# Column pieces for denominators and state in a linear-attention and feed-forward block

## The edit

The denominators become four pieces of 32 output columns, one per tile, with the tile's 128 tokens as the moving side (headsel8 repeats the head selector); VectorE inverts a 128 x 128 result in place of 128 x 64. ScalarE's widening and TensorE's transposes go: one set of eight 32-row pieces with the constant headrow widens the inverse into the unused last quarter of each score bank, and ScalarE copies it from there. Its place moves into the next pass of the loop. The state is built in pieces of 32 columns, eight per group, and from group 1 on in bank_b instead of bank_a; VectorE spreads them over the mask in two operations instead of one, and the state's products in the numerators are four pieces each. The scaling of the fc1 weights moves from VectorE to GpSimd, half of vpad1's clearing goes to ScalarE and half to GpSimd, GpSimd's causal masks come after the first group's norm, and the two bias rows are made later. The order of the first two groups and of the last outputs changes.

```diff
+        def state_part(G, b):
+            bank = bank_a if G == 0 else bank_b
+            return bank[:, 2 * D + b * JH * DH:2 * D + (b + 1) * JH * DH]
...
+            def setup_w1():
+                pool.wait_ge(q1_here, 32)
+                nc.gpsimd.tensor_scalar(w1[:], q1_sb[:], -128.0, 1.0, ALU.add, ALU.mult).then_inc(w1_step, 1)
+                pool.wait_ge(w1_step, 1)
+                nc.gpsimd.tensor_tensor(w1[:], w1[:], s1_row[:], ALU.mult).then_inc(w1_step, 1)
+                pool.wait_ge(w1_step, 2)
+                pool.wait_ge(cols_ready, 1)
+                nc.gpsimd.tensor_scalar(w1g[:], w1[:], cols[:, 3:4], 1.0, ALU.mult, ALU.mult).then_inc(w1g_ready, 1)
...
             scale_x(0)
+            masks()
             scale_x(1)
+            nc.gpsimd.memset(vpad[1][:, JH * STEP // 2:], 0.0).then_inc(zeros1_ready, 1)
+            setup_w1()
...
-            def widen_rden(G):
-                act.wait_ge(rden_ready, G + 1)
-                once(act, rdT_in_psum, G - 1)
-                nc.scalar.activation(rden_wide[:].rearrange("p t (h e) -> p (t h) e", e=DH),
-                                     rden[:, :, None].to_broadcast([P, TILES * H, DH]),
-                                     ACT.Copy).then_inc(rden_wide_ready, 1)
             def rdT_out(G):
                 act.wait_ge(rdT_in_psum, G + 1)
+                act.wait_ge(sm_ready, 4 if G == 0 else 4 * G + 2)
                 once(act, oT_ready, G - 2)
-                nc.scalar.activation(rdT[G % 2][:], bank_c[:], ACT.Copy).then_inc(rdT_ready, 1)
+                nc.scalar.activation(rdT[G % 2][:].rearrange("p (c q) -> p c q", q=P),
+                                     bank_s[:].rearrange("p (c j) q -> p c j q", c=TILES)[:, :, JH - 1, :],
+                                     ACT.Copy).then_inc(rdT_ready, 1)
...
-            act.wait_ge(rows_in_psum, 1)
-            nc.scalar.activation(boc_row[:], bank_s[:, 8, :], ACT.Copy)
-            nc.scalar.activation(b2h_row[:], bank_s[:, 9, :], ACT.Copy, scale=0.5).then_inc(rows_ready, 1)
+            nc.scalar.activation(vpad[1][:, 0:JH * STEP // 2], ones[:, 0:1].to_broadcast([P, JH * STEP // 2]), ACT.Copy,
+                                 scale=0.0).then_inc(zeros1_ready, 1)
...
             k_out(0)
+            act.wait_ge(headrow_in_psum, 1)
+            nc.scalar.activation(headrow[:], bank_s[:, 8, :], ACT.Copy, scale=0.5).then_inc(headrow_ready, 1)
...
             q_out(1)
+            act.wait_ge(rows_in_psum, 1)
+            nc.scalar.activation(boc_row[:], bank_o[:, tile(0)], ACT.Copy)
+            nc.scalar.activation(b2h_row[:], bank_o[:, tile(1)], ACT.Copy, scale=0.5).then_inc(rows_ready, 1)
...
             v_out(1)
-            widen_rden(0)
-            rdT_out(0)
-            setup_w2()
...
             nc.scalar.activation(w1c[:], bank_b[:], ACT.Copy).then_inc(w1c_ready, 1)
-            widen_rden(1)
+            rdT_out(0)
+            normalise_x(2)
             ktok_out(1)
-            rdT_out(1)
-            normalise_x(2)
+            setup_w2()
...
                     normalise_x(n + 1)
+                    rdT_out(n)
                 xT_out(n + 1)
+                if n == 1:
+                    rdT_out(n)
                 k_out(n + 1)
-                if n >= 2:
-                    normalise_t(n - 1)
+                normalise_t(n - 1)
...
                 v_out(n + 1)
-                if n == 1:
-                    normalise_t(n - 1)
                 hT_out(n - 1)
-                qm_out(n + 1, 0, 0)
+                for j in range(2 if n == 1 else 1):
+                    qm_out(n + 1, j, 0)
...
                     squares_u(n - 2)
-                widen_rden(n + 1)
                 silu(n - 1, 2)
-                rdT_out(n + 1)
...
                     use_exp()
+            rdT_out(LAST)
...
             def invert_den(G):
                 dve.wait_ge(den_in_psum, G + 1)
-                once(dve, rden_wide_ready, G - 1)
-                nc.vector.reciprocal(rden[:], bank_c[:, 0:TILES * H]).then_inc(rden_ready, 1)
+                once(dve, rdT_in_psum, G - 1)
+                nc.vector.reciprocal(rden[:], bank_c[:, 0:P]).then_inc(rden_ready, 1)
             def state_out(G):
...
                 fourth(dve, num_in_psum, G - 2, 3)
-                nc.vector.tensor_tensor(state[G % 2][:], bank_a[:, 2 * D:4 * D].rearrange("p (b f) -> p b f", b=2),
-                                        blockdiag[:, None, :].to_broadcast([P, 2, D]), ALU.mult).then_inc(state_ready, 1)
+                for b in range(2):
+                    last = nc.vector.tensor_tensor(state[G % 2][:, b, :].rearrange("p (g f) -> p g f", g=QUADS),
+                                                   state_part(G, b)[:, None, :].to_broadcast([P, QUADS, JH * DH]),
+                                                   blockdiag[:].rearrange("p (g f) -> p g f", g=QUADS), ALU.mult)
+                last.then_inc(state_ready, 1)
...
-            nc.vector.memset(vpad[1][:], 0.0).then_inc(zeros_ready, 1)
...
-            setup_w1()
             normalise_x(1)
-            setup_w1g()
...
             phi_k(0)
-            spread_q(0, 1)
+            spread_q(0, 1, 1)
...
             mask_scores(0, 1)
-            invert_den(0)
-            state_out(0)
...
             phi_q(1)
+            state_out(0)
+            invert_den(0)
...
             cumulate_k(1)
+            mask_scores(0, 3)
             stats_x(2)
-            mask_scores(0, 3)
+            invert_den(1)
+            scale_o(0)
+            mask_scores(1, 0)
             setup_b1()
-            invert_den(1)
-            mask_scores(1, 0)
-            scale_o(0)
             attention_out(0)
+            stats_a(0)
             state_out(1)
+            mask_scores(1, 1)
+            first_residual(0)
...
                     stats_a(n - 1)
-                mask_scores(n, 1)
-                if n == 1:
-                    stats_a(n - 1)
-                if n >= 2:
+                    mask_scores(n, 1)
...
                 mask_scores(n, 2)
-                if n == 1:
-                    first_residual(n - 1)
...
                 mask_scores(n, 3)
-                spread_q(n + 1, 0)
+                spread_q(n + 1, 2 if n == 1 else 1, 0)
...
             second_residual(LAST - 1)
-            last_output(LAST - 1)
...
             second_residual(LAST + 1)
+            last_output(LAST - 1)
...
                 elif G == 1:
-                    pe.wait_ge(rdT_ready, 1)
+                    pe.wait_ge(rden_ready, 1)
...
                 for c in range(TILES):
-                    last = nc.tensor.matmul(bank_c[:, c * H:(c + 1) * H], qkcum[:, tile(c)], headsel[:],
-                                            start=True, stop=True)
+                    last = nc.tensor.matmul(bank_c[32 * c:32 * c + 32, 0:P], headsel8[:, 0:2, :].rearrange("p d h -> p (d h)"),
+                                            qkcum[:, tile(c)], start=True, stop=True)
                 last.then_inc(den_in_psum, 1)
-            def transpose_rden(G):
-                pe.wait_ge(rden_wide_ready, G + 1)
-                for c in range(TILES):
-                    last = nc.tensor.matmul(bank_c[:, tile(c)], rden_wide[:, c, :], ident[:],
-                                            start=True, stop=True, is_transpose=True)
+            def widen_rden(G):
+                pe.wait_ge(rden_ready, G + 1)
+                if G == 0:
+                    pe.wait_ge(headrow_ready, 1)
+                pe.wait_ge(sm_ready, 3 if G == 0 else 4 * G + 1)
+                banks = bank_s[:].rearrange("p (g j) q -> p g (j q)", g=QUADS)
+                for h in range(2):
+                    for c in range(TILES):
+                        rows = slice(32 * c, 32 * c + 32)
+                        last = nc.tensor.matmul(banks[h * HP:(h + 1) * HP, c, BLOCKS * HP:], headrow[rows, h * HP:(h + 1) * HP],
+                                                rden[rows, :], start=True, stop=True, tile_position=(32 * c, h * HP))
...
             def transpose_k(G):
...
                 if G == 1:
-                    pe.wait_ge(state_ready, 1)
+                    pe.wait_ge(w1c_ready, 1)
+                fourth(pe, act_ready, G - 2, 3)
                 for b in range(2):
-                    v_rows = stagger(vpad[G % 2][:], 0, JH)[:, :, 2 * QUADS * b:2 * QUADS * b + QUADS, :]
-                    last = nc.tensor.matmul(bank_a[:, tile(2 + b)], ktok[:, b, :],
-                                            v_rows.rearrange("p j g e -> p g j e"), start=True, stop=True)
+                    for g in range(QUADS):
+                        quad = slice(JH * DH * g, JH * DH * (g + 1))
+                        last = nc.tensor.matmul(state_part(G, b)[quad, :], ktok[:, b, quad],
+                                                stagger(vpad[G % 2][:], 0, JH)[:, :, 2 * QUADS * b + g, :],
+                                                start=True, stop=True)
...
             def scores(G, c):
...
```

(98 more changed lines are left out.)

## The program it belongs to

```python
x = x + LN(attention(LN(x)))      # causal linear attention, 16 heads of 8
x = x + LN(ffn(LN(x)))            # quantized weights, 128 -> 512 -> 128
# attention, per head, in chunks of C = 128 tokens (2 per sequence)
q, k = elu(x@Wq.T+bq)+1, elu(x@Wk.T+bk)+1
v = x@Wv.T+bv
num = tril(q k^T) v + q S
den = sum(q * (cumsum(k) + z))    # S, z: sums over the chunks before
out = (num / den) @ Wo.T + bo     # then S += k^T v, z += sum(k)
# ffn, inside: its own layer norm with gamma, beta, and a residual
w1, w2 = (q1-128)*s1, (q2-128)*s2
y = x + 0.5 * (silu(h @ w1 + b1) @ w2 + b2)
```

## The kernel as it stood

| what | value |
|---|---|
| median of the runs | 209.55 us |
| the profiled execution's own time | 209.48 us |
| its span in the profile | 207.8 us |
| TensorE (PE) busy | 188.1 us, 91% |
| VectorE (DVE) busy | 158.2 us, 76% |
| ScalarE (ACT) busy | 129.6 us, 62% |
| GpSimd (POOL) busy | 116.0 us, 56% |
| chain that ended last | PE 42%, ACT 21%, DVE 17%, issue 10%, POOL 7% |

### One profiled run, no edit

One profiled execution on the slowest core, in us unless ns is written; L12 is line 12 of the kernel. 1 busy time (PEld: TensorE's weight loads), 2 busy tenths in 40 slices (PEclk: granted clock), 3 DMA queues, 4 the chain that ended last, 5 costly groups with the idle time before them and its releaser, 6 DMA issues.

```text
span 207.8 us, 7974 instructions
## 1 busy us (share of the span) xinstructions
PE 188.1 (91%) x3320; PEld 136.5 (66%) x3320; DVE 158.2 (76%) x382; ACT 129.6 (62%) x306; POOL 116.0 (56%) x210
## 2 busy tenths in 40 slices
PE   5779999868999999999999999999999999998970
PEld 4635777644687657966687667765786658765870
DVE  6789896996698877978697959887797857958132
ACT  3568596377472996379664987199636961335740
POOL 7330550259154288348855487438935684586853
PEclk9999999997999999999999999999999999999998
DMA  4891000000000001000010001000010001000102
GB/s 133 199 277 52 3 6 3 3 0 3 0 5 3 3 0 55 3 3 2 3 54 3 0 3 55 0 3 3 13 42 5 3 3 50 5 3 3 50 9 92
DMA packets 8073, 6.01 MB, mean 29 GB/s; under 512 B 347, under 2 KB 7014, under 8 KB 8038
## 3 DMA queue, kind: packets, MB, share of 16 engines
q1 hardware_dynamic: 8016, 5.51, 9.6%
q10 hardware_dynamic: 22, 0.01, 0.0%
HBM read 3.41 MB, written 2.10 MB: 27 GB/s over the span
## 4 chain that ended last, share of the span: by engine, by line
PE 42%; ACT 21%; DVE 17%; issue 10%; POOL 7%; POOLq 0%; DVEq 0%; ACTq 0%
PE bank_a L1123 10%; PE bank_b L1111 4%; DVE sm L722 4%; ACT sq_scrap L585 4%; PE bank_c L1080 3%; ACT z L563 3%; PE bank_c L948 3%; PE bank_s L1038 3%; PE bank_o L1065 3%; PE bank_s L1032 3%; PE bank_o L1060 2%; PE bank_a L1007 2%; PE bank_c L984 2%; ACT hT L569 2%; PE bank_a L1111 2%
## 5 line engine op out<-in xcount | busy, mean ns | idle before, releaser
L722 DVE TENSOR_TENSOR sm<-bank_s,causal 128x1536 f32<-128x1536 f32 x32 | 55.9, 1747 | 6.6 <-PE bank_s L1038 6.6
L1123 PE MATMUL bank_a<-w2c,act_h 128*128 128x128 f32 x224 | 28.6, 281 | 0.8 <-ACT act_h L577 0.8
L1123 PEld LDWEIGHTS bank_a<-w2c,act_h 128*128 128x128 f32 x224 | 26.1, 191 | 4.8 <-DVE state L770 1.9
L421 POOL TENSOR_TENSOR qkcum<-qT,kcum 128x512 f32<-128x512 f32 x8 | 10.2, 1281 | 30.1 <-issue 17.8
L1038 PE MATMUL bank_s<-qm,kT 32*64 32x256 f32 x512 | 20.4, 374 | 0.0
L1065 PE MATMUL bank_o<-sm,vpad 128*32 128x64 f32 x1024 | 20.2, 219 | 0.0
L408 POOL TENSOR_SCALAR tr<-t,r_t,nb_t 128x128 f32<-128x128 f32 x32 | 17.4, 556 | 0.4 <-POOL nb_t L401 0.2
L1111 PE MATMUL bank_a<-hT,w1c 128*128 128x512 f32 x28 | 16.0, 656 | 1.7 <-ACT hT L569 1.7
L506 ACT ACTIVATE xnT<-bank_b 128x512 f32<-128x512 f32 x7 | 4.2, 597 | 21.3 <-PE bank_b L940 21.3
L577 ACT ACTIVATE act_h<-bank_b,b1c 128x512 f32<-128x512 f32 (+1 forms) x16 | 10.5, 659 | 11.0 <-PE bank_b L1111 11.0
L1111 PE MATMUL bank_b<-hT,w1c 128*128 128x512 f32 (+1 forms) x32 | 17.1, 618 | 0.0
(11 more groups left out here) (147 smaller groups left out, 459.6 us busy)
## 6 DMA issues: line engine op xcount, KB each, us to landing
y<-o_sb SPq DMA_DIRECT2D x7, 256.0 KB, 2.3
x_all<-L_attn_x SPq DMA_DIRECT2D x3, 256.0 KB, 2.8
q_sb<-L_ffn_fc_q SPq DMA_DIRECT2D x2, 256.0 KB, 4.6
s_row<-L_ffn_fc_scales SPq DMA_DIRECT2D x2, 256.0 KB, 7.2
y<-o_sb SPq DMA_DIRECT2D x2, 128.0 KB, 1.8
w_raw<-L_attn_Wk SPq DMA_DIRECT2D x1, 64.0 KB, 2.4
w_raw<-L_attn_Wq SPq DMA_DIRECT2D x1, 64.0 KB, 2.4
w_raw<-L_attn_Wv SPq DMA_DIRECT2D x1, 64.0 KB, 2.2
```

Of the source, the lines that this page charges most:

```text
L421: nc.gpsimd.tensor_tensor(qkcum[:], qT[G % 2][:], kcum[:], ALU.mult).then_inc(qkcum_ready, 1)
L722: nc.vector.tensor_tensor(sm[c % 2][:].rearrange("p g b q -> p g (b q)"), bank_s[:].rearrange("p (g j) q -> p g (j q)", g=QUADS)[:, :, 0:B ...
L1123: last = nc.tensor.matmul(fc2_bank(U)[:, tile(c)], act_h[:, i, tile(c)], w2c[:, i, :], start=i == 0, stop=i == FB - 1)
```

## Measured

Change in run time: -5.8%.

The kernel after took 197.72 us (median of 4 runs, 197.08 to 198.01) against 209.42 us before: a ratio of 0.9425, 95% interval 0.937 to 0.948. The profiled execution took 198.01 us with a span of 196.3 us, against 207.8 us before.

What follows compares the result with a forecast made beforehand. TensorE was taken to bind the steady passes, idle about half a microsecond of some 22.8 us; 209.5 less 8 for the passes and 1.8 for the start gave about 199.8 us, range 195.5 to 205.

Steps and rivals of the forecast that it cites:

- 1.3 us of TensorE in a pass: Steady passes: shorter denominators, widening and state save TensorE about 1.3 us in each of seven passes, 9 us.
- ScalarE's widening, 0.53 us on the chain, is gone: Steady passes: ScalarE's widening goes, fc1 follows sooner, and so most of TensorE's saving can be taken.
- VectorE takes one of nine microseconds back: Steady passes: longer inversion and split state masking keep VectorE busy about 20 of 21.5 us; 8 of 9 us counted.
- 1.5 to 2 us off the start: Start: without vpad1's clearing, weight scaling on VectorE and early causal masks, the loads bound it; 1.5 to 2 us off.
- The order of the outputs counted as nothing: End of the kernel: the new order of the outputs was counted as nothing.
- The order of the first two groups counted as nothing: First two groups: their new order was counted as nothing.
- The other side: Every pass: longer inversion 0.5 us, new wait 1 us, pieces not overlapping; about 213 us; chance of slower 0.05.

## Review

### Why the prediction was right

The time was forecast as 199.8 us, 195.5 to 205, and came out at 197.7 us. The main cause was named and is shown: the small products hold TensorE for less time in each steady pass. With the denominators put back alone the kernel took 205.1 us, with the state put back alone 200.0 us, with both 206.3 us and a pass of exactly the old 22.8 us, against 197.7 us and 21.3 us. So 8.6 to 9.6 of the 11.7 us are these two parts, and the denominators are three quarters of that.

**1.3 us of TensorE in a pass.** Measured: 1.47 us. The denominators were to save 0.6 us on TensorE, at 0.27 us for their eight pieces. They hold it for 0.36 us in place of 0.89, and the fc1 product ahead of them holds it 0.09 us longer, so it is 0.44 us. The widening was to save 0.35 us and was undersized. That came from 0.66 us, the duration of the transposes, less 0.27 us for the pieces, and the pieces did hold TensorE for 0.27 us. But the transposes held it for 0.49 us, and TensorE had stood idle for 0.28 us before them. From the start of the fc1 product ahead of them to the numerators the kernel before took 1.90 us, the kernel after 1.06 us and the pieces' 0.27, so 0.57 us went. Putting the denominators and the widening back made the pass 1.09 us longer. The state was to save 0.35 us and saved 0.38, all in its building.

**ScalarE's widening, 0.53 us on the chain, is gone.** Right as a wait, not as work. With a copy of the same shape put back at the same place, which nobody waits for, the kernel took 197.6 us and its pass stayed at 21.34 us. What the widening cost was TensorE's wait for it, 0.28 us a pass, not its 0.53 us; this is read from the trace, since no run shortened the widening alone.

**VectorE takes one of nine microseconds back.** It did not. The inversion did grow, from 0.556 to 0.953 us. But VectorE was busy for 18.7 us of a 21.3 us pass, not for 20, and the pass did not feel it: TensorE was busy for 21.1 us. By the profiled spans the two parts gave 8.9 us, 7.4 us of it in the five passes between the output projections of groups 1 and 6 and 1.7 us ahead of them, where 9 us had been added up from seven passes and 8 us counted.

**1.5 to 2 us off the start.** Wrong in its last step: that only the loads would bound the start once VectorE no longer cleared vpad1 or scaled the weights. It held for the first statistics, which started 1.5 us sooner and waited for the load of x, and the first transposes were still 1.2 us ahead. But the work that left VectorE went to GpSimd and slowed VectorE from there: beside GpSimd's product of weights and scales VectorE's qT took 1.76 us where before it took 0.68. The first scores started at 15.89 us, against 15.96. With that GpSimd work moved behind its first product, and nothing else changed, they started at 13.99 us (0.2 us of this is an earlier load of x) and the kernel took 195.9 us. The slow operation moved along with it.

The Trainium skill, SBUF — State Buffer, section "SBUF: two separate sides", says that VectorE and GpSimd share a pair of ports under an exclusive lock, and that a VectorE operation with two SBUF inputs meets it only against a GpSimd operation that reads SBUF. By that rule qT, which reads q_exp and q_lin and started 0.16 us behind GpSimd's product, stands until that product is done. The trace nearly agrees: the product ended at 13.50 us, and qT at 14.04 us, 0.54 us later, which is a little less than the 0.68 us that qT takes alone.

**The order of the outputs counted as nothing.** Wrong, and it helped to make up for the start. With VectorE's old order of the last outputs put back the kernel took 198.9 us, so this swap of one line is worth 1.2 us.

**The order of the first two groups counted as nothing.** This stays open. Up to group 1's output projection the kernel with both parts put back was 1.35 us ahead of the kernel before (56.12 against 57.47 us). Of this 0.5 us stood at its first scores already, and there x's load had landed 0.4 us sooner than in the kernel after. In both kernels the clock fell once on the way, at different places. The fall made the way from fc1's first product to that projection 8.93 us in the kernel before, where a later pass took 7.76 us, so it cost 1.2 us; the early fall in the kernel after cost 0.55 us. If it cost the same with both parts put back, 0.6 us of the 1.35 us are the place of the fall, which is an estimate, and little is left for the order and the moved setup. No run told these apart.

**The other side**, a longer inversion and a new wait for a later mask in every pass, up to 213 us, did not come about in the steady passes. The new wait shows once, for the last group: TensorE stood 0.59 us for the copy to rdT ahead of the scores at 166.84 us.

So the total was right to 2.1 us, in part by luck. By the profiled spans, 11.5 us went: 8.9 us by the two parts, where 8 was forecast; 1.3 us behind group 6's projection by the outputs' order, where nothing was; and 1.35 us ahead of group 1's projection, where 1.8 us was forecast for a reason that gave next to nothing by the first scores.

### What to carry to other kernels

Where TensorE is full, cut what its small products hold it for: 16 output columns on a full array cost 0.89 us a group, the same sums as 32-column pieces side by side 0.36. Price a row of pieces with what stands ahead of it too: the change of shape cost 0.1 us here, and the state's pieces in the numerators won nothing by it. Price a product by the time from its start to the next one's start, and count the idle time ahead of it: the transposes showed as 0.66 us, but they held TensorE for 0.49 us behind 0.28 us of waiting.

Work moved from VectorE to GpSimd is not gone from VectorE. Look at what VectorE does in that stretch. An operation on two SBUF tiles took 1.1 us longer beside GpSimd's product here; the mask of the scores, which reads bank_s in PSUM and one SBUF tile, took 1.76 us beside such a product (22.21 us in the kernel after) and 1.75 us where GpSimd stood (15.33 us in the kernel with the weights moved back). So GpSimd's work belongs beside the latter kind, or where VectorE waits.

In an engine's fixed order, an operation that waits for a long chain belongs behind those whose data comes sooner: one line of order was worth 1.2 us here.

### What the runs showed of the hardware

Full-width products followed by 32-column pieces: in the kernel after, the last full one held TensorE for 1.06 us ahead of the state's pieces (93.71 to 94.77 us, and the same from 84.06 to 85.12 us). With the state put back as whole products it held it for 0.96 us (94.71 to 95.67 us, and the same from 106.79 to 107.75 us).

In seven of the eight profiled executions the granted clock fell once before the last slice, after TensorE had stood idle for a while. Where it fell was not set by the program alone: the kernel with the ScalarE copy has the same program as the kernel after up to there, and yet its clock stayed at 1.00 over that place and fell from 27.5 to 31 us. TensorE's clock in stretches of the kernel after (columns: length, each engine's busy time and instructions, granted clock, DMA):

```profile
13.00:16.00 3.00, 1.08 (x17) 0.92 (x23) 2.96 (x4) 2.18 (x7) 1.50 (x2) 1.00 0.89 267
16.70:20.10 3.40, 3.40 (x12) 1.52 (x5) 3.40 (x5) 1.26 (x2) 0.00 (x0) 0.50 0.11 30
```

TensorE was busy for 1.08 of 3.0 us, and from 16.7 us on the clock was 0.50, the level of 1.2 GHz. Two projections and their neighbours took 2.01 and 1.57 us on the chain, where the kernel before has 1.06 and 0.86 us, 1.7 us more. The kernel before had its fall later: busy for 0.66 of the 3 us from 45 to 48 us, then 0.61 on average to 52 us.

What the early fall cost the kernel is less than what it cost TensorE. Two profiled executions had no fall in that stretch, those of the kernel with the ScalarE copy and of the kernel with GpSimd's weights moved back. From the first scores to the widening of group 0 they took 11.74 us (15.75 to 27.49) and 11.73 us (13.99 to 25.72), the kernel after 12.29 us (15.89 to 28.18). So the fall cost 0.55 us up to there. The rest of its 1.7 us went into a wait: in the two executions without it TensorE stood 1.06 and 1.04 us for VectorE's state, in the kernel after not at all. The slow kT at 20.33 us cost nothing up to there. Of the 2.3 us by which the profiled span with the weights moved back is shorter, 1.9 us stood at the first scores, and the other 0.4 us is about what the fall cost.
